# Six row buffers instead of four and five block buffers instead of seven in a segment-sum kernel

## The chip, the cores and the metric

The kernel runs on one core of one Trainium2 chip. The metric is the device time of one execution in microseconds (us). Three runs took 1654.48, 1656.57 and 1658.29 us; their median, 1656.57 us, is the time before.

## What is computed

One layer of a graph network with a residual and a layer norm. There are 6250 nodes with 128 features and 206250 edges with 128 features, and all values are float32:

```python
agg  = segment_sum(edge_attr, src, num_segments=6250)      # sum of the edges of each node
h    = concatenate([x, agg], axis=1) @ W1 + b1             # 256 -> 256
out  = h @ W2 + b2                                         # 256 -> 128
y    = x + out
return (y - mean(y)) / sqrt(var(y) + 1e-5)                 # over the 128 features
```

The edges are in no order of `src`, so nearly all of the time goes into the segment sum. W1 and W2 are multiplied together once, at the start.

## The kernel before

The nodes are cut into 42 buckets of 149 nodes. The kernel first writes each edge, as a record of 129 words (128 features and the node's number in its bucket), to a place in a scratch tensor in HBM, `bounce`, in which the edges of a bucket stand together; then it reads `bounce` back in **blocks** of 512 records and sums each block into the accumulator `acc` of its bucket. There are 526 blocks.

Records come into `bounce` in two ways.

- **Row groups.** 324 groups of 384 edges are loaded (`data`), sorted by bucket on TensorE (`sort(g)`, lines 1270 to 1274, 36 matmuls), and copied by ScalarE from PSUM into a row buffer, three copies a group (lines 668 to 670). GpSimd then scatters the buffer with one indirect DMA (line 570). VectorE prepares the operands of the sort: `place` (line 1024) and half of the bytes (line 1017); it makes those of group g only when the sort of group g-3 is done. The row buffers are `rows[:, g % RSLOTS]`. ScalarE may overwrite one when its scatter has landed: `if g >= RSLOTS: act.wait_ge(*landed_before(g))`, just ahead of line 668. RSLOTS is 4.
- **Raw tiles.** The other 642 tiles of 128 edges skip the sort. They are loaded into `raw` and GpSimd scatters each with an indirect DMA of its own (line 560). GpSimd's order is fixed in the code: row group g, then the raw tiles that a table (`tiles_after`) gives to g, none up to group 23, 12 for ten groups up to group 86, 17 for ten after that, and at the end the 164 that are left after the last row group. So GpSimd issues 966 scatters in one fixed sequence.

**Blocks.** SyncE loads block n with `load_block(n)`; its wait and its issue are

```python
if n >= BLKS:
    sp.wait_ge(block_done, n - BLKS + 1)
row = sp.value_load(block_row[0:1, n:n + 1], ...)
sp.dma_start(blk[:, n % BLKS, :], bounce[bass.ds(row, P), :])   # line 492
```

so a load waits until TensorE has finished the block that last used its buffer, n-7 with BLKS at 7. VectorE makes a one-hot matrix of the block's node numbers (`make_onehot`, line 1032; two such buffers, so that of block n waits for block n-2 on TensorE), TensorE multiplies it with the block (`sum_block`, line 1251; 8 matmul records a block in the trace), and VectorE adds the result to `acc` (line 1041). The blocks start at group 86: TensorE's order is sort(g), sum of block g-86, sort(g+1), and so on; SyncE issues the load of block g-82 in its step g, behind the load of `data` (line 437, waits for the sorts) and at times of `raw` (line 445, waits for a scatter of raw tiles to land). Blocks 238 to 525, which are left after the last sort, follow each other directly.

A block can be read only when all records of its part of `bounce` have landed, so `load_block` has gates (lines 485 and 488). With this data, the load of block 247 waits for all 324 row scatters, that of block 283 for 492 of the raw tiles, and that of block 406 for all 642. After block 525, TensorE multiplies `acc` by the joined weights, and VectorE and ScalarE normalise and store the result.

Of the kernel before, what the change touches and what calls it, by code (L numbers as in the profile page):

```python
# [5 lines left out]
def bass_segment_sum_resnorm_kernel(nc, x, src, edge_attr, w1, b1, w2, b2, out):  # L6
# [65 lines left out]

    LG = 2
    LSLOTS = 4
    RSLOTS = 4
    SORTS = 3
    BSLOTS = 12
    BLKS = 7
    BANKS = 4
    LR = 2  # L80
    RLOADS = 4
# [40 lines left out]
    def tiles_after(g):  # L122
        slow, fast = max(0, min(g, BLOCK_FROM) - RAW_FROM + 1), max(0, g - BLOCK_FROM)
        return min((12 * slow + 17 * fast) // 10, TILES)
# [23 lines left out]
    with ExitStack() as ctx:  # L148
        ctx.enter_context(nc.allow_non_contiguous_dma(reason="b1 as a column, chunk starts"))

        def sb(name, shape, dt):
            return ctx.enter_context(nc.sbuf_tensor(name, shape, dt))
# [4 lines left out]
        def sem(name):  # L157
            return ctx.enter_context(nc.semaphore(name))
# [25 lines left out]
        place = sb("place", [P, SORTS, T, S], bf16)  # L184
        rows = sb("rows", [P, RSLOTS, RW], f32)
        half_cols = NB * BC // 2
# [5 lines left out]
        starts = sb("starts", [P, 2, NB, BATCH], f16)  # L192
        blk = sb("blk", [P, BLKS, RW], f32)
        src_i = pool_w[:, 0:COLS].bitcast(i32)
# [108 lines left out]
        starts_loaded = [sem(f"starts_loaded{i}") for i in range(2)]  # L303
        landed = [sem(f"landed{i}") for i in range(RSLOTS)]
        block_loaded = [sem(f"block_loaded{i}") for i in range(BLKS)]
        stored = sem("stored")
# [107 lines left out]
        def landed_before(g):  # L414
            return landed[g % RSLOTS], DMA * (g // RSLOTS)

# [3 lines left out]
        def _(sp):  # L420
# [58 lines left out]
            def load_block(n):  # L479
                if n == 0:  # L480
                    sp.wait_ge(blocks_ready, 2 * len(LISTS))
                for j in range(SEGS):
                    if n == (AFTER[j - 1] if j else 0):
                        for i in range(RSLOTS):
                            sp.wait_ge(landed[i], DMA * len(range(i, min((j + 1) * BATCH, Y), RSLOTS)))
                        for i in range(RLOADS):
                            if j >= BATCHES:
                                sp.wait_ge(raw_landed[i], DMA * LT * len(range(i, (LOADS_A, LOADS_R)[j - BATCHES], RLOADS)))
                if n >= BLKS:
                    sp.wait_ge(block_done, n - BLKS + 1)  # L490
                row = sp.value_load(block_row[0:1, n:n + 1], min_val=0, max_val=(BLOCKS - 1) * P)
                sp.dma_start(blk[:, n % BLKS, :], bounce[bass.ds(row, P), :]).then_inc(block_loaded[n % BLKS], DMA)

# [14 lines left out]
        def _(pool):  # L508
# [57 lines left out]
            for g in range(Y):  # L566
                if g % BATCH == 0:
# [3 lines left out]
                    out=bounce[:, :], out_offset=bass.IndirectOffsetOnAxis(ap=row_at[:, g:g + 1], axis=0),  # L571
                    in_=rows[:, g % RSLOTS, :], in_offset=None).then_inc(landed[g % RSLOTS], DMA)
                for n in range(tiles_after(g - 1), tiles_after(g)):
# [158 lines left out]
        def _(dve):  # L732
# [294 lines left out]
            def make_onehot(n):  # L1027
                dve.wait_ge(block_loaded[n % BLKS], DMA * (n // BLKS + 1))
                if n >= 2:
                    dve.wait_ge(block_done, n - 1)  # L1030
                keys = blk[:, n % BLKS, :].rearrange("p (k c) -> p k c", c=DW)[:, :, D:DW]
                nc.vector.tensor_tensor(onehot[:, n % 2, :, :], node_iota[:, :].unsqueeze(1).to_broadcast([P, C, W]),  # L1032
                                        keys.to_broadcast([P, C, W]), ALU.is_equal).then_inc(onehot_ready, 1)
# [319 lines left out]
```

## Time and profile before

The profile is of one execution on the chip. Its own time is 1649.21 us, 7.4 us under the median of the three timed runs; its span (first to last instruction) is 1647.6 us.

| | |
|---|---|
| time, median of 3 runs | 1656.57 us |
| profiled execution: time, span | 1649.21 us, 1647.6 us |
| mean granted clock of TensorE | 0.959 of full speed |
| busy: TensorE, VectorE, GpSimd, ScalarE | 1481.1, 1319.4, 1049.7, 786.1 us |
| instructions: row scatters, raw scatters, block loads | 324, 642, 526 |
| moved by DMA | 408.92 MB, 248 GB/s over the span |

A busy engine is not yet the bound. The views used here say of each engine what ended its idle time, and how long after its issue a transfer's data was used. Times within the trace are us from the start of the span; durations in a timeline are us.

### The profile page before, as it was taken

How to read it: one execution, taken by the hardware profiler on the slowest of the kernel's cores; microseconds unless marked ns; L12 is line 12 of the kernel's file. 1: busy time of each engine (PE TensorE's matmuls, PEld its weight loads, DVE VectorE, ACT ScalarE, POOL GpSimd, SP SyncE). 2: the span in 40 equal slices, each digit the busy share in tenths (PEclk: the TensorE clock that was granted, in tenths of full speed). 3: DMA queues.
4: the chain of work that ended last, by engine and by line, in shares of the span. 5: the costliest groups of instructions: out<-in, count | busy, mean ns of one | idle time of the engine just before them, and what ended most of it. 6: DMA issues, size and time to landing. Idle time of an engine off the chain costs nothing.

```text
span 1647.6 us, 49830 instructions
## 1 busy us (share of the span) xinstructions
PE 1481.1 (90%) x16835; PEld 1350.7 (82%) x16835; DVE 1319.4 (80%) x3655; ACT 786.1 (48%) x2166; POOL 1049.7 (64%) x1014
## 2 busy tenths in 40 slices
PE   7479999889899999899999989998888999949996
PEld 3368888779799988899988889888887888839996
DVE  9879887989877878987987777776656888839887
ACT  6368787676465566566556556554440000000005
POOL 1233677877777777777777777777777777740000
PEclk9689999899999999999999999999999999979998
DMA  9774666678788888888888888888878999948882
GB/s 324 274 253 143 181 199 186 202 237 268 253 258 271 270 259 264 260 264 261 271 265 263 256 277 271 260 258 254 267 233 268 314 310 312 324 128 230 232 231 79
DMA packets 348014, 408.92 MB, mean 248 GB/s; under 512 B 30099, under 2 KB 237074, under 8 KB 347634
## 3 DMA queue, kind: packets, MB, share of 16 engines
q1 hardware_dynamic: 278182, 259.10, 53.4%
q0 software_dynamic: 48144, 133.61, 22.1%
q10 hardware_dynamic: 21436, 13.03, 2.7%
q8 instruction: 136, 2.23, 0.6%
q14 instruction: 116, 0.95, 0.2%
HBM read 252.47 MB, written 153.16 MB: 246 GB/s over the span
## 4 chain that ended last, share of the span: by engine, by line
POOL 39%; PE 25%; issue 16%; DMA 8%; DVE 6%; ACT 5%; POOLq 1%; DVEq 0%; SPq 0%; ACTq 0%
POOL bounce L560 28%; POOL bounce L570 11%; PE p_sort L1251 8%; DMA bounce<-rows,row_at 7%; PE p_sort L1272 3%; PE p_sort L1274 3%; PE p_sort L1270 3%; PE p_y L1251 1%; ACT arena L642 1%; ACT rows L670 1%; ACT rows L669 1%; PE p_raw L1251 1%; PE p_y L1310 1%; DVE place L1024 1%; PE p_last L1270 1%
## 5 line engine op out<-in xcount | busy, mean ns | idle before, releaser
L560 POOL DMA_INDIRECT bounce<-raw,raw_at x642 | 675.2, 1052 | 195.7 <-issue 195.1
L1274 PE MATMUL p_sort<-byte,place 128*128 128x128 bf16 x3888 | 693.6, 220 | 0.0
L1272 PE MATMUL p_sort<-byte,place 128*128 128x128 bf16 x3888 | 693.4, 220 | 0.0
L1032 DVE TENSOR_TENSOR onehot<-node_iota,blk 128x596 f32<-128x596 f32 x526 | 409.4, 778 | 199.8 <-PE p_y L1251 92.2
L1270 PE MATMUL p_sort<-data,place 128*128 128x129 bf16 x2907 | 523.3, 224 | 14.2 <-DVE byte L1017 13.0
L570 POOL DMA_INDIRECT bounce<-rows,row_at x324 | 350.5, 1082 | 150.9 <-issue 78.5
L1272 PEld LDWEIGHTS p_sort<-byte,place 128*128 128x128 bf16 x3888 | 384.4, 99 | 8.0
L1274 PEld LDWEIGHTS p_sort<-byte,place 128*128 128x128 bf16 x3888 | 378.8, 97 | 0.0
L1251 PE MATMUL p_sort<-onehot,blk 128*128 128x149 f32 x2304 | 338.4, 300 | 41.9 <-DVE onehot L1032 36.4
L1251 PEld LDWEIGHTS p_sort<-onehot,blk 128*128 128x128 f32 x2304 | 309.6, 192 | 70.8 <-DMA blk<-bounce 32.3
L1024 DVE TENSOR_SCALAR place<-slot_iota,slot_f 128x512 bf16<-128x512 f16 x972 | 307.9, 371 | 23.9 <-PE p_sort L1274 20.8
L668 ACT CAST rows<-p_last 128x129 bf16<-128x129 f32 x324 | 100.0, 309 | 438.9 <-DMA bounce<-rows,row_at 321.7
L1270 PEld LDWEIGHTS p_sort<-data,place 128*128 128x128 bf16 x2907 | 284.9, 98 | 24.3 <-issue 17.2
L670 ACT CAST rows<-p_sort 128x512 uint16<-128x512 f32 x324 | 245.6, 758 | 0.0
L1270 PE MATMUL p_last<-data,place 128*128 128x129 bf16 x969 | 184.8, 224 | 53.3 <-ACT rows L668 52.6
L669 ACT CAST rows<-p_sort 128x387 bf16<-128x387 f32 x324 | 195.8, 604 | 0.0
L635 ACT ACTIVATE byte<-data 128x384 bf16<-128x384 uint8 x323 | 174.7, 541 | 1.9 <-DVE c L799 1.9
L1017 DVE CAST byte<-data 128x384 bf16<-128x384 uint8 x323 | 174.7, 541 | 0.0
L1251 PE MATMUL p_y<-onehot,blk 128*128 128x149 f32 x952 | 153.7, 305 | 0.0
L1251 PE MATMUL p_raw<-onehot,blk 128*128 128x149 f32 x952 | 151.1, 301 | 0.0
L1270 PEld LDWEIGHTS p_last<-data,place 128*128 128x128 bf16 x969 | 94.6, 98 | 61.9 <-ACT rows L668 61.4
L1251 PEld LDWEIGHTS p_y<-onehot,blk 128*128 128x128 f32 x952 | 132.8, 195 | 6.5 <-issue 4.9
(218 smaller groups left out, 1340.6 us busy)
## 6 DMA issues: line engine op xcount, KB each, us to landing
blk<-bounce SPq DMA_DIRECT2D x526, 258.0 KB
data<-in_edge_attr_dram SPq DMA_DIRECT2D x161, 384.0 KB
raw<-in_edge_attr_dram SPq DMA_DIRECT2D x82, 384.0 KB
bounce<-zeros SPq DMA_DIRECT2D x5, 2064.0 KB, 19.2
bounce<-raw,raw_at POOLq DMA_INDIRECT x642
raw<-in_edge_attr_dram ACTq DMA_DIRECT2D x25, 384.0 KB
bounce<-zeros SPq DMA_DIRECT2D x22, 258.0 KB, 4.3
bounce<-zeros POOLq DMA_DIRECT2D x21, 258.0 KB, 4.6
```

The lines of the kernel that those rows point to most:

```text
L560: pool.indirect_dma_start(out=bounce_e[:, :], out_offset=bass.IndirectOffsetOnAxis(ap=raw_at[:, n:n + 1], axis=0), in_=raw[:, n // T % RGR ...
L570: pool.indirect_dma_start(out=bounce[:, :], out_offset=bass.IndirectOffsetOnAxis(ap=row_at[:, g:g + 1], axis=0), in_=rows[:, g % RSLOTS, : ...
L635: nc.scalar.activation(byte1[:, g % SORTS, :, :], tile_of(g)[:, :, 0:D].bitcast(u8)[:, :, 1::4], ACT.Copy, scale=256.0).then_inc(byte1_rea ...
L669: nc.scalar.copy(to[:, 0:(C - 1) * DW].bitcast(bf16)[:, 1::2], p_sort[g % 2][:, 0:(C - 1) * DW])
L670: nc.scalar.copy(to.rearrange("p (k c) -> p k c", c=DW)[:, :, 0:D].bitcast(u16)[:, :, 0::2], p_sort[g % 2][:, 512:512 + C * D].rearrange(" ...
L1017: nc.vector.tensor_copy(byte0[:, g % SORTS, :, :], tile_of(g)[:, :, 0:D].bitcast(u8)[:, :, 0::4]).then_inc(byte0_ready, 1)
L1024: nc.vector.tensor_scalar(place[:, g % SORTS, t, :], slot_iota[:, :, :].rearrange("p k r -> p (k r)"), slot_f[:, g * T + t:g * T + t + 1], ...
L1032: nc.vector.tensor_tensor(onehot[:, n % 2, :, :], node_iota[:, :].unsqueeze(1).to_broadcast([P, C, W]), keys.to_broadcast([P, C, W]), ALU. ...
L1251: last = nc.tensor.matmul(p_block(n), lhsT=blk[:, n % BLKS, k * DW:k * DW + D], rhs=onehot[:, n % 2, k, :], start=(k == 0), stop=(k == C - 1))
L1270: nc.tensor.matmul(upper(g, k), lhsT=lhsT, rhs=tile[:, t, :].bitcast(bf16)[:, 1::2], start=(t == 0), stop=(t == T - 1))
L1272: nc.tensor.matmul(lower(g, k), lhsT=lhsT, rhs=byte1[:, g % SORTS, t, :], start=(t == 0), stop=False)
L1274: last = nc.tensor.matmul(lower(g, k), lhsT=lhsT, rhs=byte0[:, g % SORTS, t, :], start=False, stop=(t == T - 1))
```

## The change

Two constants:

```diff
-    RSLOTS = 4
+    RSLOTS = 6
     SORTS = 3
     BSLOTS = 12
-    BLKS = 7
+    BLKS = 5
```

A row buffer and a block buffer have the same size (128 partitions of 2064 bytes), so the memory in use stays the same. ScalarE's copy of group g now waits for the scatter of group g-6 instead of g-4, and the load of block n waits for the sum of block n-5 instead of n-7. The semaphores `landed` and `block_loaded`, one for each buffer, become six and five. No engine gets an instruction more or less, and their order stays the same; the one memset that clears the row buffers (line 541, on GpSimd) covers 128x3096 words instead of 128x2064.

## Rows read from the trace of the kernel before

**Rows 1.** Busy us by stretch: TensorE, weight loads, VectorE, ScalarE, GpSimd; clock, DMA, GB/s.

```profile
core 0: us, PE busy (x) PEld busy (x) DVE busy (x) ACT busy (x) POOL busy (x), PEclk, DMA share, GB/s
700.00:800.00 100.00, 95.83 (x1248) 90.70 (x1245) 80.98 (x252) 60.68 (x167) 77.14 (x76) 0.97 0.84 264
1300.00:1400.00 100.00, 93.86 (x644) 85.08 (x644) 84.17 (x162) 2.62 (x13) 77.29 (x75) 1.00 0.97 310
1500.00:1550.00 50.00, 49.54 (x348) 45.77 (x347) 44.90 (x87) 0.00 (x0) 0.00 (x0) 1.00 0.83 230
```

**Rows 2.** Waits, whole span: who for whom, total us, times, longest.

```profile
ACT rows L668 <- DMA bounce<-rows,row_at: 321.7, 154, 8.4
...
POOL bounce L570 <- ACT rows L670: 63.5, 65, 3.8
...
POOL arena L544 <- PE p_sort L1160: 38.8, 1, 38.8
```

**Rows 3.** Waits between 100 and 200 us.

```profile
POOL bounce L570 <- ACT rows L670: 52.4, 29, 3.8
...
ACT rows L668 <- DMA bounce<-rows,row_at: 8.4, 1, 8.4
```

**Rows 4.** Waits between 400 and 700 us.

```profile
ACT rows L668 <- DMA bounce<-rows,row_at: 109.8, 53, 5.5
...
POOL bounce L570 <- ACT rows L670: 3.7, 12, 0.3
```

**Rows 5.** ScalarE's timeline, group 4: start, us, instruction, idle before and releaser.

```profile
103.44 0.31 ACT L668 CAST rows<-p_last 128x129 bf16<-128x129 f32 x1 [8.41 <-DMA bounce<-rows,row_at]
```

**Rows 6.** VectorE's timeline at the same place: `place` of group 8.

```profile
105.06 1.07 DVE L1024 TENSOR_SCALAR place<-slot_iota,slot_f 128x512 bf16<-128x512 f16 x3 [5.69 <-PE p_sort L1274]
```

**Rows 7.** SyncE's timeline, 84 to 113 us: x, then the data of group 8.

```profile
86.27 0.99 SPq L476 DMA_DIRECT2D arena<-in_x_dram  x1
...
88.19 24.56 SPq L437 DMA_DIRECT2D data<-in_edge_attr_dram  x4
```

**Rows 8.** The memset of the row buffers: min/median/max ns, first and last start.

```profile
L541 POOL MEMSET rows<- x1: 1809/1809/1809, 5.6 to 5.6; 128x2064 f32 x1
```

**Rows 9.** SyncE's own waits between 1240 and 1470 us.

```profile
SPq L488 <- DMA bounce<-raw,raw_at: 26.0, 2, 18.5
```

**Rows 10.** SyncE's timeline: loads of blocks 247, 248, 404, 406 and 407.

```profile
1246.11 0.33 SPq L492 DMA_DIRECT2D blk<-bounce  x1
1247.21 0.33 SPq L492 DMA_DIRECT2D blk<-bounce  x1
...
1438.51 0.33 SPq L492 DMA_DIRECT2D blk<-bounce  x1
...
1467.02 0.33 SPq L492 DMA_DIRECT2D blk<-bounce  x1
1468.12 0.33 SPq L492 DMA_DIRECT2D blk<-bounce  x1
```

**Rows 11.** VectorE's timeline: one-hots of blocks 247, 248, 404, 405, 406, 407, 525.

```profile
1249.00 0.78 DVE L1032 TENSOR_TENSOR onehot<-node_iota,blk 128x596 f32<-128x596 f32 x1 [5.10 <-DMA blk<-bounce]
...
1251.72 0.78 DVE L1032 TENSOR_TENSOR onehot<-node_iota,blk 128x596 f32<-128x596 f32 x1 [1.23 <-DMA blk<-bounce]
...
1444.01 0.78 DVE L1032 TENSOR_TENSOR onehot<-node_iota,blk 128x596 f32<-128x596 f32 x1 [0.43 <-DMA blk<-bounce]
...
1445.06 0.77 DVE L1032 TENSOR_TENSOR onehot<-node_iota,blk 128x596 f32<-128x596 f32 x1
...
1469.55 0.78 DVE L1032 TENSOR_TENSOR onehot<-node_iota,blk 128x596 f32<-128x596 f32 x1 [23.38 <-DMA blk<-bounce]
...
1471.25 0.78 DVE L1032 TENSOR_TENSOR onehot<-node_iota,blk 128x596 f32<-128x596 f32 x1 [0.55 <-DMA blk<-bounce]
...
1608.98 0.78 DVE L1032 TENSOR_TENSOR onehot<-node_iota,blk 128x596 f32<-128x596 f32 x1
```

**Rows 12.** The one-hots between 1500 and 1600 us, grouped.

```profile
L1032 DVE TENSOR_TENSOR onehot<-node_iota,blk x87: 771/780/781, 1500.3 to 1599.7; 128x596 f32<-128x596 f32 x87
```

**Rows 13.** VectorE's waits for a block, 1249 to 1446 us: us, times.

```profile
  DMA blk<-bounce: 14.8, 18
```

## The prediction

> **What bounds the kernel now.** I read the table by stretch first, then who waits for whom, stage by stage, then the timelines where the stages meet. The waits of the whole span seem to invite the change: ScalarE stands 321.7 us, in 154 waits, for a row buffer whose scatter has not landed [rows 2]. But a wait is worth only what it makes the next engine wait. The rows go to GpSimd, and between 400 and 700 us, where ScalarE waits 109.8 us for landings, GpSimd waits for rows 12 times and never over 0.3 us [rows 4]: it always has a finished row at hand. Its fixed sequence of 966 scatters is the pacemaker there; ScalarE and TensorE run ahead of it as far as the buffers allow and then stand still, which costs nothing. That GpSimd's busy share is only 77 of 100 us while TensorE's is 95.8 [rows 1] misleads: issue time between scatters isn't counted as busy.
>
> The span falls into four parts. Up to about 200 us GpSimd waits for rows, 52.4 us of them between 100 and 200 [rows 3]. Then it runs without a stop to its last scatter. Its last row scatter opens the gate of block 247, loaded at 1246.11 [rows 10], and its last raw scatter the gate of block 406, loaded at 1467.02 after SyncE has waited up to 18.5 us for it [rows 9, 10]. Between them lies what I call the **contended tail** (blocks 247 to 405, one-hots from 1249.00 to 1445.06, 158 periods of 1.24 us [rows 11]) and after them the **clear tail** (blocks 406 to 525). The contended tail has spare time: VectorE stands 23.38 us before block 406 [rows 11]. The clear tail has none: it runs at 100/87 = 1.15 us a block [rows 12] to the last one-hot at 1608.98, and 38.6 us of other work follow to the end of the span.
>
> **Six row buffers: a gain of some 4 us at the start.** In the steady stage the two more buffers let ScalarE run further ahead of an engine that never waits: zero, and GpSimd's own queue is the cover. They count once, where GpSimd waits for rows. Its first scatter has to wait for the zeroing of `bounce`, and with four buffers full ScalarE stands 8.41 us for the landing of row 0 [rows 5]; that holds up TensorE, and VectorE 5.69 us [rows 6]. With six buffers groups 4 and 5 go on. VectorE, which from there on works almost without a gap, would start group 8 at up to 5.69 us sooner, at 99.4; but the data of groups 8 and 9 is issued only at 88.19, behind the 3.1 MB of x at 86.27 [rows 7]. x and two loads of 0.39 MB are 3.9 MB, and at the 310 GB/s that the busiest stretch shows [rows 1] they take 12.7 us, to 99 at the earliest and some 2.5 us more to land (the landing of block 406's load, below): about 101. So VectorE gains 105.06 - 101 = 4 us (bounds 2 and 5.69). All of GpSimd's later sequence comes that much sooner, and both gates with it. The larger memset is 1.5 x 1.81 us, 0.9 more [rows 8], and lies ahead of a 38.8 us wait of GpSimd [rows 2]: nothing; without that cover it would be 0.9.
>
> **Five block buffers in the stage with sorts: nothing.** There a period (sort and block) is about 3.6 us. A load now starts when block n-5 is done, and VectorE needs it when block n-2 is done, three periods or 10.8 us later; the longest that a row below shows from issue to use is 5.50 us. Behind the waiting load on SyncE stand the loads of `data` and `raw`; the first waits for a later sort anyway, the second has some groups in hand. If the cover failed, the stall would first eat the lead of ScalarE over GpSimd.
>
> **Five block buffers in the tails: here it costs.** Now a buffer goes round this circle: block done; SyncE reads the row number and issues, 1.10 us between two loads that wait for nothing (1467.02 and 1468.12 [rows 10]) less the 0.33 of the issue, so 0.77; landing, from issue to one-hot; one-hot, 0.78 [rows 11]; TensorE, 49.54 us for 348/8 = 43.5 blocks, 1.14 [rows 1]. Without the landing that is 2.69 us, and the period can't be below (2.69 + landing)/buffers. The landing is read from one-hots that waited for their block [rows 10, 11]:
>
> - clear: block 406 1469.55 - 1467.02 = 2.53, block 407 3.13 us;
> - contended (raw loads and scatters share the DMA engines, share 0.97 [rows 1]): block 247, just after a pause, 2.89, block 248 4.51, block 404 5.50 us.
>
> *Clear tail.* With 3.13, the one that had others in flight, the circle is 5.82 us: with seven buffers 0.83 a block, far under 1.15, with 2.2 us to spare a round; with five 1.164, with nothing to spare. Blocks are used in order, so a late landing now holds up all behind it and an early one gives nothing back. The two rows differ by 0.6; I add a tenth of it and take 1.23 (bounds 1.15, no change, and 1.29, twice the addition).
>
> *Contended tail.* With 2.89, 4.51 and 5.50 the floor is 1.12 (then the present 1.24 stays), 1.44 and 1.64. I take 4.51, the middle one, with the same kind of allowance: 1.46. That seven buffers run out here too, 18 waits of 14.8 us in all [rows 13], says that landings over 7 x 1.24 - 2.69 = 6 us exist already.
>
> *Sum*, on the profile's span. First one-hot of block 247 at 1249.0 - 4 = 1245.0. The raw scatters end 4 us sooner, so contention ends at about 1463; by then (1463 - 1245)/1.46 = 149.3 periods are done, and block 406 is not reached: its gate is open when SyncE comes to it, and the spare 23 us are used up. Of 278 periods 128.7 are left, at 1.23: 158.3 us. The last one-hot is at 1245 + 218 + 158.3 = 1621.3 instead of 1608.98: **12.3 us later**. Added to the median (the profiled run lies 7.4 us under it, before and presumably after): 1656.6 + 12.3 = 1668.9, 0.7% slower.
>
> **Rivals.** (a) *Landings get shorter with fewer loads in flight*, to about 2.9 as in block 247's row, and both tails keep their pace: only the 4 us are left, 1652.6, faster. For it: with five buffers fewer loads share the engines, and the clear tail uses only 0.83 of them. Against it: the raw traffic that made 4.51 of the second load after a pause stays, and GpSimd's pace fixes it.
> The Trainium skill, in "DMA: Bandwidth & Descriptors", section "Latency and other measured facts", speaks for (a): most of a transfer's fixed cost is the memory's answer, and "Lighter HBM load → smaller fixed cost". By that rule the time is the 1652.6 of (a); the trace bears it out between the tails (2.53 and 3.13 against 4.51 and 5.50), not yet within one.
> (b) *Half of it*: periods of 1.38 and 1.18. (1463 - 1245)/1.38 = 158; block 406 just meets its gate, 120 periods at 1.18 are 141.6, the last one-hot comes at 1604.6 plus what the loads need to refill, 2 to 4 us: 1608, no change, 1656.
> (c) *Landings stay at 5.50 in the contended tail*: 1.64 gives 133 periods to 1463, 145 at 1.29 are 187: 1650, 41 us later, 1698.
> (d) *ScalarE's 321.7 us were on the path after all.* TensorE would then win part of its 5 idle us in 100 [rows 1] over 850 us, some 40 us, against the 12 lost above: about 1629. Against it stands GpSimd, which never waits over 0.3 us [rows 4].
>
> **How the numbers follow.** The forecast, 4 to 25 us slower, gets 0.64; (c) and what lies between it and the forecast 0.11; (b) 0.10; (a) 0.12; (d) 0.03. About 0.2%, or 3.3 us, is what a measurement of this kernel can tell from no change. So slower 0.75, same 0.10, faster 0.15. The range must leave out no more than 2 in 10: from 1652 (which takes in (a)) to 1686 (a period of 1.55 in the contended tail: 140.6 + 137.4 periods, the last one-hot at 1632 to 1638).
>
> **What would show it.** GpSimd's waits for rows between 100 and 200 us fall by about 4 us, and its last scatter comes at about 1460 instead of 1464; ScalarE's wait at group 4 is gone and a smaller one stands at group 6. SyncE waits for TensorE's sum (line 491) in nearly every load of both tails; VectorE's waits for blocks grow from 14.8 us to some 45 in the contended tail, and the 23.38 us before block 406 vanish. TensorE's matmul records per 50 us in the clear tail fall from 348 to about 325. It is wrong if the one-hots of the clear tail stay at 87 per 100 us, or if the 23 us gap before block 406 is still there.

## The result, and the profile after

The changed kernel takes 1672.12 us (median of four runs, 1670.87 to 1676.43), the kernel before beside it 1655.53 (four runs, 1647.71 to 1658.29): a ratio of 1.0129, with a 95% interval from 1.0101 to 1.0157. It is slower by more than the 0.2% that can be told apart. The profiled execution took 1676.43 us, its span is 1674.8, 27.2 more than the 1647.6 of before.

Where these 27.2 us lie, one-hot by one-hot (before from [rows 11], after from VectorE's timeline below):

| stretch | before, us | after, us | difference |
|---|---|---|---|
| start to the one-hot of block 247 | 1249.00 | 1243.28 | -5.72 |
| block 247 to block 405, 158 periods | 196.06 (1.241 each) | 238.40 (1.509) | +42.34 |
| block 405 to block 406 | 24.49 | 1.05 | -23.44 |
| block 406 to block 525, 119 periods | 139.43 (1.172) | 153.40 (1.289) | +13.97 |
| last one-hot to the end of the span | 38.6 | 38.6 | 0.0 |

VectorE's timeline of the changed kernel at those blocks (247, 405, 406, 525), and the one-hots between 1500 and 1600 us, grouped:

```profile
1243.28 0.78 DVE L1032 TENSOR_TENSOR onehot<-node_iota,blk 128x596 f32<-128x596 f32 x1 [6.04 <-DMA blk<-bounce]
...
1481.68 0.78 DVE L1032 TENSOR_TENSOR onehot<-node_iota,blk 128x596 f32<-128x596 f32 x1
...
1482.73 0.77 DVE L1032 TENSOR_TENSOR onehot<-node_iota,blk 128x596 f32<-128x596 f32 x1
...
1636.13 0.78 DVE L1032 TENSOR_TENSOR onehot<-node_iota,blk 128x596 f32<-128x596 f32 x1
```

```profile
L1032 DVE TENSOR_TENSOR onehot<-node_iota,blk x78: 771/779/781, 1500.2 to 1599.2; 128x596 f32<-128x596 f32 x78
```

Block 406 follows 405 without any wait; before, VectorE stood there for 23.38 us. In the clear tail 78 blocks are done in 100 us, and were 87 [rows 12]. The table by stretch, which answers to [rows 1], shows who does less work in a given time:

```profile
core 0: us, PE busy (x) PEld busy (x) DVE busy (x) ACT busy (x) POOL busy (x), PEclk, DMA share, GB/s
700.00:800.00 100.00, 92.65 (x1213) 87.13 (x1213) 80.26 (x248) 61.21 (x169) 77.77 (x73) 0.98 0.82 259
1300.00:1400.00 100.00, 78.35 (x504) 71.19 (x504) 66.15 (x127) 2.62 (x13) 77.26 (x74) 0.95 0.87 267
1500.00:1550.00 50.00, 45.86 (x313) 41.32 (x312) 40.91 (x79) 0.00 (x0) 0.00 (x0) 1.00 0.73 202
```

GpSimd's part is nearly the same in the first two stretches (73 and 74 instructions, 76 and 75 before). TensorE and VectorE have lost a fifth of their work between 1300 and 1400 us, and the DMA engines carry 267 GB/s where they carried 310: no engine is busier, each waits for another. The chain of waits, followed back from the end of the changed kernel, names the new member:

```profile
POOL 33%; PE 21%; DMA 16%; issue 15%; DVE 9%; ACT 4%; SPq 2%; POOLq 1%; DVEq 0%; ACTq 0%
POOL bounce L560 20%; POOL bounce L570 12%; DMA blk<-bounce 10%; PE p_sort L1251 8%; DMA bounce<-raw,raw_at 3%; PE p_sort L1272 3%; PE p_sort L1274 3%; PE p_sort L1270 2%; DVE onehot L1032 2%; SPq L491 1%; DMA bounce<-rows,row_at 1%; ACT arena L642 1%; PE p_y L1251 1%; DVE place L1024 1%; PE p_raw L1251 1%
```

Before, the landing of block loads was not among the fifteen lines that the chain named; here it is 10% of the span. The raw scatters (line 560) fall from 28 to 20%: the chain now leaves GpSimd at the last row scatter and runs through the block circle from there on, where before it stayed on GpSimd to the last raw scatter.

In the two tails (1230 to 1460 and 1460 to 1675 us) the waits are, of VectorE for a block and of SyncE for TensorE's sum:

```profile
DVE onehot L1032 <- DMA blk<-bounce: 48.6, 40, 6.0
...
SPq L491 <- PE p_sort L1251: 54.5, 57, 3.2
```

```profile
DVE onehot L1032 <- DMA blk<-bounce: 17.8, 32, 1.6
...
SPq L491 <- PE p_sort L1251: 19.2, 40, 1.7
```

VectorE's 14.8 us of [rows 13] have become 48.6 in the contended tail. The clear tail, which went through at 87 blocks in 100 us, now has 17.8 us of waits for blocks, and SyncE stands there 40 times.

At the start, ScalarE's copy of group 4 has no wait any more (it starts at 95.85 instead of 103.44 [rows 5]), a smaller one stands at group 6, and VectorE's `place` of group 8 waits for its data and no longer for a sort:

```profile
95.85 0.30 ACT L668 CAST rows<-p_last 128x129 bf16<-128x129 f32 x1
...
107.51 0.30 ACT L668 CAST rows<-p_last 128x129 bf16<-128x129 f32 x1 [2.75 <-DMA bounce<-rows,row_at]
```

```profile
104.23 0.91 DVE L1024 TENSOR_SCALAR place<-slot_iota,slot_f 128x512 bf16<-128x512 f16 x3 [3.93 <-DMA data<-in_edge_attr_dram]
```

In the steady stage (400 to 700 us) ScalarE's wait for landings, 109.8 us before [rows 4], is down to 37.3; in its place SyncE waits 146.6 us (76.5 before) for raw scatters ahead of its loads of `raw` (line 445):

```profile
ACT rows L668 <- DMA bounce<-rows,row_at: 37.3, 19, 4.2
```

```profile
SPq L445 <- DMA bounce<-raw,raw_at: 146.6, 22, 9.3
```

### The profile page after: what moved, and what is told of

Same layout as the page of the kernel before. It is cut to its first block, busy times and chain, and to the rows that moved or that the text cites. A ratio compares the mean times of both kernels' runs of the same rounds, so it can differ in the third digit from the quotient of the medians.

```text
span 1674.8 us, 49839 instructions
## 1 busy us (share of the span) xinstructions
PE 1485.6 (89%) x16835; PEld 1353.6 (81%) x16835; DVE 1313.9 (78%) x3655; ACT 790.7 (47%) x2166; POOL 1048.5 (63%) x1014
## 4 chain that ended last, share of the span: by engine, by line
POOL 33%; PE 21%; DMA 16%; issue 15%; DVE 9%; ACT 4%; SPq 2%; POOLq 1%; DVEq 0%; ACTq 0%
POOL bounce L560 20%; POOL bounce L570 12%; DMA blk<-bounce 10%; PE p_sort L1251 8%; DMA bounce<-raw,raw_at 3%; PE p_sort L1272 3%; PE p_sort L1274 3%; PE p_sort L1270 2%; DVE onehot L1032 2%; SPq L491 1%; DMA bounce<-rows,row_at 1%; ACT arena L642 1%; PE p_y L1251 1%; DVE place L1024 1%; PE p_raw L1251 1%
## 5 line engine op out<-in xcount | busy, mean ns | idle before, releaser
L570 POOL DMA_INDIRECT bounce<-rows,row_at x324 | 342.3, 1057 | 148.4 <-issue 82.5
L1251 PE MATMUL p_sort<-onehot,blk 128*128 128x149 f32 x2304 | 348.9, 303 | 68.5 <-DVE onehot L1032 64.6
L1251 PEld LDWEIGHTS p_sort<-onehot,blk 128*128 128x128 f32 x2304 | 315.6, 195 | 101.8 <-DMA blk<-bounce 57.8
L1024 DVE TENSOR_SCALAR place<-slot_iota,slot_f 128x512 bf16<-128x512 f16 x972 | 302.4, 366 | 23.8 <-PE p_sort L1274 17.5
L607 ACT COPY raw<-key_f 128x6 f32<-128x6 f32 x107 | 21.5, 204 | 339.5 <-DMA bounce<-raw,raw_at 339.3
```

Of the source, the lines that this page charges most:

```text
L570: pool.indirect_dma_start(out=bounce[:, :], out_offset=bass.IndirectOffsetOnAxis(ap=row_at[:, g:g + 1], axis=0), in_=rows[:, g % RSLOTS, : ...
L1024: nc.vector.tensor_scalar(place[:, g % SORTS, t, :], slot_iota[:, :, :].rearrange("p k r -> p (k r)"), slot_f[:, g * T + t:g * T + t + 1], ...
L1251: last = nc.tensor.matmul(p_block(n), lhsT=blk[:, n % BLKS, k * DW:k * DW + D], rhs=onehot[:, n % 2, k, :], start=(k == 0), stop=(k == C - 1))
```

## The experiments

Theory: the five block buffers cost what is lost, through the circle block done, row number read, load issued, landed, one-hot, sum; the six row buffers give a little at the start. Rivals: the row buffers do the harm (GpSimd or the raw loads collide with something new), the two parts work on each other, or the tail is bound by something other than the number of buffers, such as the transfers themselves.

**One half alone: five block buffers.**

```diff
-    BLKS = 7
+    BLKS = 5
```

> Five block buffers, but four row buffers as before. Theory (five block buffers lengthen both tails, the row buffers only win about 4 us at the start): slower than before by the 16.6 us of the change and the 4 us that the row buffers no longer win, 1672 to 1678; periods of the contended tail near 1.51 and of the clear tail near 1.29 us as in the changed kernel. Rival (the row buffers do the harm: ScalarE and TensorE run further ahead, SyncE waits longer for raw scatters to land, and loads come late): then five block buffers alone cost little, 1654 to 1660, and the clear tail stays near 1.15 us.

1679.28 us against 1649.01: 1.0191, from 1.0168 to 1.0213; 1672 to 1678 us were expected. This half carries the whole loss, and more. (In this and all later runs the kernel before, run beside, took 1648 to 1650 us, less than the 1655.53 us above, on which the expected times were built; the ratios are what can be compared.)

**The other half alone: six row buffers.** Memory is too short for six and seven, so the zeros that clear `bounce` at the start are taken from the last block buffer, which no load uses by then.

```diff
-    RSLOTS = 4
+    RSLOTS = 6
...
-        zeros = sb("zeros", [P, RW], f32)
...
+        zeros = blk[:, BLKS - 1, :]
```

> Six row buffers with all seven block buffers; the room is found by letting the source of the zeros lie in the last block buffer, which no load uses before the zeroing is over. Theory: only the early gain is left, 1649 to 1653; SyncE's waits for raw scatters between 400 and 700 us stay near 147 us as in the changed kernel (they were 76.5) and cost nothing; the tails are as before the change. Rival (the row buffers do the harm): 1665 or more.

1641.44 us, 0.9953 (0.9934 to 0.9971), a larger gain than the 4 us expected. The product of the two halves is 0.9953 x 1.0191 = 1.0143, and the whole change measured 1.0129 with an interval that holds it: they add up and don't work on each other. Of some 1650 us the rows give 7.7 (4.8 to 11), the blocks cost 31.5 (28 to 35). The tail of this kernel is that of before, gap and all; its one-hot of block 406 and the group of the clear tail:

```profile
1461.97 0.78 DVE L1032 TENSOR_TENSOR onehot<-node_iota,blk 128x596 f32<-128x596 f32 x1 [23.63 <-DMA blk<-bounce]
```

```profile
L1032 DVE TENSOR_TENSOR onehot<-node_iota,blk x87: 771/780/781, 1499.6 to 1599.1; 128x596 f32<-128x596 f32 x87
```

Its SyncE waits 146.8 us for raw scatters in the steady stage, as the changed kernel's does, and it is faster than before: that wait costs nothing that shows in the time.

**One buffer more.** Six of each, `zeros` as before.

```diff
-    BLKS = 5
+    BLKS = 6
```

> Six block buffers, six row buffers. Theory (a circle that every buffer goes round, so a floor of circle time over buffers): the clear circle is 5 x 1.29 = 6.4 us in the changed kernel, over six 1.07, under the 1.15 that VectorE allows: the clear tail is back at 1.15 to 1.18; the contended circle 5 x 1.51 = 7.5, over six 1.26 to 1.30, so block 405 is done before the gate of block 406 opens, and the time is that of seven buffers less the early gain, 1650 to 1656. Rival (each buffer taken away costs the same, a share of the DMA rate): half of the 20 us, 1660 to 1664.

1646.39 us, 0.9972 (0.995 to 0.9994). The clear tail is nearly back (85 blocks in 100 us), the contended one is between (141 one-hots from 1250 to 1440 us; 122 with five, 153 before), and of the gap ahead of block 406 5.97 us are left:

```profile
1468.98 0.78 DVE L1032 TENSOR_TENSOR onehot<-node_iota,blk 128x596 f32<-128x596 f32 x1 [5.97 <-DMA blk<-bounce]
```

So one buffer more takes away nearly all of the loss while the transfers stay what they were. In the clear tail they could not be the bound in any case: there the changed kernel's DMA engines are less busy (0.73) than those of before (0.83 [rows 1]).

**Half a us less in the circle, five buffers.** SyncE reads the row number ahead of its wait for TensorE and not behind it. Nothing else is changed; the number of buffers stays at five.

```diff
+                row = sp.value_load(block_row[0:1, n:n + 1], min_val=0, max_val=(BLOCKS - 1) * P)
                 if n >= BLKS:
                     sp.wait_ge(block_done, n - BLKS + 1)
-                row = sp.value_load(block_row[0:1, n:n + 1], min_val=0, max_val=(BLOCKS - 1) * P)
```

> The changed kernel, but SyncE reads a load's row number before it waits for the buffer, so that some 0.6 us (0.77 less what is left behind the wait) leave the circle. Theory: periods shrink by 0.6/5 = 0.12 us, to about 1.39 in the contended and 1.17 in the clear tail; block 406 then about meets its gate, and the time falls to 1650 to 1658. Rival (the tails are bound by the rate of the DMA engines with fewer transfers in flight, and SyncE's part is not in the circle): landing grows by what SyncE saves, and the time stays within 4 us of 1672.

1649.62 us, 0.9993 (0.9976 to 1.0009): the loss is gone, with the buffers of the changed kernel. Its clear tail:

```profile
L1032 DVE TENSOR_TENSOR onehot<-node_iota,blk x85: 771/780/781, 1499.7 to 1598.9; 128x596 f32<-128x596 f32 x85
```

This is the sharpest of the runs. It touches one step of the circle, outside of transfers and buffers, and the tails follow: in the profiles, from the one-hot of block 247 to that of block 525 they take 368.28 us, 392.85 in the changed kernel and 359.98 before. (Its block 247 is also 8 us sooner than the changed kernel's; that lies ahead of the tails, and nothing shows that the edit made it.) Means over the blocks of the clear tail, worked out from the record of each load's issue and landing and from the one-hots, show the step itself:

| us | issue to landing | landing to one-hot | one-hot to issue of block n+5 | sum | sum / 5 |
|---|---|---|---|---|---|
| five buffers | 3.17 | 0.31 | 2.98 | 6.46 | 1.29 |
| five buffers, row number read early | 3.1 | 0.39 | 2.44 | 5.93 | 1.19 |

0.54 us is gone from one step, the circle is shorter by as much, and the period, a fifth of it, by 0.10. At 1.19 the circle is still a little longer than the 1.15 that the other engines need.

**The same edit where the circle is not the bound.** Six row buffers, seven block buffers (`zeros` as in the kernel of one half), early read.

> Six row buffers, all seven block buffers (the source of the zeros lies in the last block buffer) and the row number read before the wait for the buffer. Theory: with seven buffers the circle (6.4 us in the clear tail) is not the limit, 0.92 against 1.15 us, so the early read wins nothing in the clear tail; in the contended one it takes away part of the 14.8 us that VectorE waited there, which only widens the spare time ahead of the gate of block 406. Time as with six rows and seven blocks, 0.993 to 0.997 of before. Rival (SyncE's 1.10 us a load is itself the pace of the clear tail): the clear tail falls under 1.13 us and the time to 0.99 of before.

1642.20 us against 1650.24, 0.9952 (0.9932 to 0.9971); without the early read it was 0.9953. With seven buffers the half microsecond is worth nothing, as the circle's slack of some 2 us a round says.

**What makes the contended landings long.** The changed kernel, but ScalarE's 25 loads of raw tiles in the tail bring 2 words a partition instead of 768. The raw rows are then not the right ones; number and order of the scatters stay.

```diff
-                    act.dma_start(raw[:, at * LR:(at + 1) * LR, :, 0:D],
-                                  edges_v[:, MAIN + j * LT:MAIN + (j + 1) * LT, :].rearrange(
-                                      "p (g t) f -> p g t f", t=T)).then_inc(raw_loaded[at], DMA)
+                    act.dma_start(raw[:, at * LR, 0, 0:2],
+                                  edges_v[:, MAIN + j * LT, 0:2]).then_inc(raw_loaded[at], DMA)
```

> The changed kernel, but the 25 loads of raw tiles that ScalarE issues after the last sort bring 2 words a partition instead of 768, so their data is wrong; the raw scatters stay. Theory (the landing of a block is longer in the contended tail because raw loads share the DMA engines): the contended period falls from 1.51 to between 1.29 (that of the clear tail) and 1.40 us, block 405 is done near the gate of block 406, and the time is 1652 to 1664. Rival (the scatters, not the loads, make the landing long, or it is long whatever runs beside): the period stays over 1.45 us and the time at 1668 to 1676.

One run: 1651.26 us, where the changed kernel has 1672.12. The stretch from 1250 to 1440 us, first of the changed kernel, then of this one:

```profile
1250.00:1440.00 190.00, 149.90 (x980) 135.61 (x978) 127.57 (x244) 4.64 (x23) 147.32 (x141) 0.96 0.87 267
```

```profile
1250.00:1440.00 190.00, 167.86 (x1133) 149.55 (x1132) 148.79 (x284) 4.57 (x23) 146.41 (x144) 1.00 0.85 249
```

GpSimd scatters as before (141 and 144), and 142 blocks are done instead of 122. The mean from issue to landing, over the block loads issued in this stretch, falls from 4.19 to 3.45 us, against 3.1 in the clear tail: two thirds of what contention adds comes from the loads of raw tiles. The rest stays where the scatters are; no run took them away. The rate fell by only 18 GB/s, as 20 more blocks were loaded in the same time.

**The start: what holds group 8 once the row buffers don't.** The changed kernel with the transfer of x moved on SyncE from ahead of the groups' loads into its step for group 5, behind the data of groups 8 to 11.

```diff
-            sp.wait_ge(y0_cleared, 1)
-            sp.dma_start(y0[:, 0:NT, :], x_v).then_inc(x_loaded, DMA)
-            sp.dma_start(y0[0:NREST, NT, :], x[P * NT:NODES, :]).then_inc(x_loaded, DMA)
...
+                if g == 5:
+                    sp.wait_ge(y0_cleared, 1)
+                    sp.dma_start(y0[:, 0:NT, :], x_v).then_inc(x_loaded, DMA)
+                    sp.dma_start(y0[0:NREST, NT, :], x[P * NT:NODES, :]).then_inc(x_loaded, DMA)
```

> The changed kernel, but SyncE issues the load of x, 3.1 MB, in its step 5, behind the data of groups 8 to 11, instead of ahead of them. Theory (in the start the data of group 8, behind x, takes back part of the gain of the six row buffers): VectorE's wait for data at group 8, 3.9 us in the changed kernel, is gone, and the row of group 8 is copied about 3 us sooner than the 113.3 us there; the time is 1 to 4 us lower, not more than a single run can tell. Rival (the landing of row 0 sets group 6 and all behind it): group 8 is copied no sooner than 112.5 us.

One run: 1662.53 us. The row scatter of group 24, the first that leaves the start's disorder behind, in the changed kernel and in this one (line numbers are one higher here):

```profile
166.76 0.96 POOL L570 DMA_INDIRECT bounce<-rows,row_at  x1 [1.68 <-ACT rows L670]
```

```profile
162.67 0.96 POOL L571 DMA_INDIRECT bounce<-rows,row_at  x1 [1.67 <-ACT rows L671]
```

4.1 us sooner; before, it came at 168.6. One profile each would be little, but all six with six row buffers and x ahead of the groups' loads have this scatter at 165.9 to 167.0, and the three with six row buffers and x later at 162.4 to 163.1. The place named in the prediction, the data of group 8 behind x, did bind. The time of the one run, 9.6 us below the changed kernel's median, is more than the 1 to 4 us expected and more than these 4.1.

**Six rows, seven blocks, x later.** The two gains together.

> Six row buffers, all seven block buffers (the source of the zeros lies in the last block buffer), and the load of x issued in SyncE's step 5, behind the data of groups 8 to 11. Theory (the start is worth what it gives GpSimd's sequence, and that gain reaches the end because both gates follow it): 4 us less than six rows and seven blocks alone, as the row of group 24 was scattered 4.1 us sooner with x later (162.7 against 166.8 us): 0.991 to 0.995 of before. Rival (the 4 us are lost again on the way, in GpSimd's slower scatters): 0.995 to 0.998.

1635.93 us against 1648.38, 0.9922 (0.9895 to 0.9949): faster than the kernel before and the changed one. Its interval overlaps that of six rows and seven blocks alone (0.9934 to 0.9971), so by time alone the second gain is likely and not certain.

**A question on the side: why some scatters are long.** A scatter of 128 rows takes 0.96 us, some 15% of them about 1.5. Since GpSimd's sequence is the pacemaker for 1300 us, it was worth four kernels. Two of them take from VectorE's addition of a block what could disturb GpSimd: the register read (the sum is always added at the first column, so that it lands in the wrong place), and its width (8 of 149 words are added).

```diff
-                at = dve.value_load(block_at[0:1, n:n + 1], min_val=0, max_val=PAD)
...
-                here = acc[:, bass.ds(at, W)]
+                here = acc[:, 0:W]
```

> The kernel before (four rows, seven blocks), but every block is added to the first 149 words of the accumulator, so that VectorE reads no place from a register and the sums land in the wrong nodes. A side question: scatters on GpSimd take 0.96 us or, one in eight, about 1.5, and the time between the first and last of them differs from run to run. Theory A (the register read ahead of the add is what they collide with): scatters over 1.2 us between 430 and 1100 us fall from 76 to under 15, and the last scatter comes 20 to 40 us sooner. Theory B (they collide with the one-hot or the add itself): still 60 to 90 of them.

```diff
-                here = acc[:, bass.ds(at, W)]
-                nc.vector.tensor_tensor(here, here, p_block(n), ALU.add).then_inc(block_added, 1)
+                here = acc[:, bass.ds(at, 8)]
+                nc.vector.tensor_tensor(here, here, p_block(n)[:, 0:8], ALU.add).then_inc(block_added, 1)
```

> The kernel before, but VectorE adds only the first 8 of 149 words of each block, so the sums are wrong. Theory (the add is what a scatter of 1.5 us collides with): scatters over 1.2 us between 430 and 1100 us fall from 76 to under 35. Rival (the one-hot): 60 to 90 of them.

Of the scatters between 430 and 1100 us, 76 are longer than 1.2 us in the kernel before, 78 with the fixed place, 79 with the short addition (1653.87 and 1642.12 us, one run each). The addition is not the cause. The one-hot was next: a quarter of it is made, 149 of 596 words (the other three quarters of a buffer stay as blocks 0 and 1 left them).

```diff
-                keys = blk[:, n % BLKS, :].rearrange("p (k c) -> p k c", c=DW)[:, :, D:DW]
-                nc.vector.tensor_tensor(onehot[:, n % 2, :, :], node_iota[:, :].unsqueeze(1).to_broadcast([P, C, W]),
-                                        keys.to_broadcast([P, C, W]), ALU.is_equal).then_inc(onehot_ready, 1)
+                K1 = C if n < 2 else 1
+                keys = blk[:, n % BLKS, :].rearrange("p (k c) -> p k c", c=DW)[:, 0:K1, D:DW]
+                nc.vector.tensor_tensor(onehot[:, n % 2, 0:K1, :], node_iota[:, :].unsqueeze(1).to_broadcast([P, K1, W]),
+                                        keys.to_broadcast([P, K1, W]), ALU.is_equal).then_inc(onehot_ready, 1)
```

> The kernel before, but VectorE makes only the first quarter of each one-hot from block 2 on (149 of 596 words), so the sums are wrong. The side question again, what the scatters of about 1.5 us collide with. Theory (the one-hot): scatters over 1.2 us between 430 and 1100 us fall from 76 to under 35 and the last scatter comes 15 us sooner or more. Rival (the add behind it): as many as before, 60 to 90.

17 long scatters instead of 76, and 519 in the same 670 us instead of 496 (GpSimd's row of the stretch from 430 to 1100 us: busy, instructions, clock, DMA share, GB/s; before and then this kernel):

```profile
430.00:1100.00 670.00, 519.15 (x496) 0.98 0.84 264
```

```profile
430.00:1100.00 670.00, 511.86 (x519) 1.00 0.87 277
```

It took 1588.66 us in its one run, but a kernel that skips three quarters of the one-hots is faster in the tails too, so that time is no price of the scatters.

**The one-hot in pieces.** The fastest kernel above, with the one-hots of blocks 0 to 237 (`EARLY` is 238) made in four instructions of 149 words, all of the work done.

```diff
-                nc.vector.tensor_tensor(onehot[:, n % 2, :, :], node_iota[:, :].unsqueeze(1).to_broadcast([P, C, W]),
-                                        keys.to_broadcast([P, C, W]), ALU.is_equal).then_inc(onehot_ready, 1)
+                Q = 1 if n < EARLY else C
+                for k in range(0, C, Q):
+                    last = nc.vector.tensor_tensor(onehot[:, n % 2, k:k + Q, :],
+                                                   node_iota[:, :].unsqueeze(1).to_broadcast([P, Q, W]),
+                                                   keys[:, k:k + Q, :].to_broadcast([P, Q, W]), ALU.is_equal)
+                last.then_inc(onehot_ready, 1)
```

> The version with six row buffers, seven block buffers and x later, with the one-hots of blocks 0 to 237 made in four instructions of 149 words each instead of one of 596. Theory (a scatter of 1.5 us is one that a long one-hot holds up, and pieces let it through): few scatters over 1.2 us between 430 and 1100 us, under 30, and the last scatter 10 to 30 us sooner than at 1449 us; time 0.975 to 0.988 of before. Rival (it is the amount of VectorE's one-hot work, not the length of an instruction): 60 or more such scatters, and VectorE, with some 0.2 us more work a block, leaves the time at 0.99 or above.

1623.91 us against 1648.58: 0.9862 (0.9802 to 0.9922), the lowest ratio of the kernels that do all of the work; the interval still touches that of the kernel without the split. 37 long scatters are left of that kernel's 72 (under 30 were expected), and the last raw scatter starts at 1439.36; without the split it starts at 1448.95.

## Why the prediction was right, and where its sizes were off

**Direction held, and the mechanism of the block buffers.** 1668.9 us were forecast, 1672.12 measured, inside the range; slower was the likeliest case. That the time came within 3 us is in part luck, since both terms of the sum, with opposite signs, were put at about half. Step by step:

- *GpSimd is the pacemaker, and more row buffers give nothing in the steady stage.* The first held, the second up to about 1080 us: ScalarE's wait between 400 and 700 us fell to a third, and GpSimd's instructions between 430 and 1100 us are 496 in the kernel before and in that with six row buffers alone. From row group 280 on, the last 160 us of the stage, the zero was wrong (see the row buffers' worth, below). Rival (d), ScalarE's 321.7 us on the path, falls: it put some 40 us on them, and six row buffers alone gave 7.7.
- *Six row buffers, some 4 us at the start.* The mechanism held, and half of the size: group 4 without a wait, one at group 6, the data behind x as the next limit, which the later x showed. But that data, put at 101 us, which is where it lands before (101.17), lands at 104.21 after the change; what delays it is not shown. So VectorE starts group 8 at 104.23 instead of 105.06, a gain of 0.8 us where the prediction had 4 with a lower bound of 2. It starts it at 103.81 with rows alone and at 104.65 with six of each. And the scatter of group 24 comes 1.8 us sooner (2.0 with rows alone). GpSimd's waits for rows between 100 and 200 us went from 52.4 [rows 3] to 44.3, twice the 4 us told, in good part because its first scatter starts 5.6 us later in this profile. That the last raw scatter starts at 1460.12 instead of 1463.82, 3.7 us sooner and nearly the 4 forecast, is luck: the other half came later along GpSimd's sequence, where the prediction had zero.
- *What the rows are worth in time was mis-sized.* 7.7 us (4.8 to 11) measured against 4. In the profile of rows alone the last raw scatter is 7.6 us sooner (1456.24 against 1463.82), and the gain beyond the start lies in one stretch, from the scatter of row group 280 to that of the last, group 323. It takes 158.3 to 161.0 us in the four kernels with four row buffers and whole one-hots (159.6 before), and 151.6 to 154.3 in all eight with six row buffers and whole one-hots (152.2 after the change, 151.6 with rows alone), and GpSimd waits there for rows never over 0.3 us in either. The scatters themselves are shorter: of the 116 in this stretch 20 to 26 are longer than 1.2 us with four row buffers, 9 to 14 with six. What makes a scatter long is shown in the last section.
- *Five buffers in the stage with sorts: nothing.* Held: with blocks alone the last raw scatter starts at 1463.2, where it was.
- *The spare time ahead of block 406 is used up.* Held to the letter: 23.38 us before, none after.
- *The circle.* Its parts held: a mean landing of 3.17 in the clear tail where 3.13 was put. **The allowance was too small in both tails.** In the clear one 0.06 was added to 1.164, and 78 one-hots in 100 us make 1.28, so half of what was needed. In the contended one only 0.02 was added to 1.44 (the "same kind of allowance" would have been 0.06), and 122 in 190 us make 1.56. The means say what is missing in the clear tail: 2.69 + 3.17 = 5.86 us were counted, 6.46 measured. From the landing to the one-hot 0.31 us pass that the sum left out (a hand-over, or the block ahead still being made), and from the one-hot to the next issue 2.98 where 2.69 was put. Together they are 0.60 us a circle, or 0.12 a block. In the contended tail the same two steps take 0.46 and 3.12, and the landing 4.19, less than the 4.51 put: 7.77 us, or 1.55 a block. The single landing that was read there was too long, and hid a part of what the sum left out.
- *The sum.* By its own steps with the measured periods, (1460.1 - 1243.3)/1.557 = 139 periods lie in the contended tail, and 139 at 1.28 in the clear one are 178 us: the last one-hot at 1638 (1636.13 measured, 1621.3 forecast). So the blocks cost 31.5 us where the prediction had 12.3 + 4 = 16.3, and the rows gave back 7.7 where it had 4. The forecast time is only 3 us off, but as a ratio it was 1668.9/1656.57 = 1.0074, and 1.0129 was measured (1.0101 to 1.0157): the loss is nearly twice what was told. The profiles overstate it in their turn: 27.2 us between the spans, 16.6 between the medians, since the changed kernel's profiled run is 4.3 us above its median and that of before 6.3 below the 1655.53 run beside it.

**Rival (a), shorter landings with fewer loads in flight,** was half true. Landings in the contended tail did fall: of the loads issued between 1250 and 1440 us the mean is 4.74 us before, 4.38 with six buffers, 4.19 with five. By the rule that the prediction quoted from the Trainium skill ("DMA: Bandwidth & Descriptors", section "Latency and other measured facts") that is the direction to expect, and the traces agree with the direction here; no run tells the memory's answer from the sharing of the DMA engines. But 0.55 us less per landing does not make up for two buffers fewer: for the old pace of 1.24 a circle of five may last 6.2 us, and what is not landing already takes 3.6. In the clear tail nothing fell (3.18 and 3.17).

**The checks.** SyncE was to wait in nearly every load of both tails. It waited in 57 of the some 140 loads of the first and in 40 of as many of the second. A late landing holds up all blocks behind it; these have landed by then and go through at TensorE's pace, SyncE issues their successors with hardly a wait, and the next late one ends the run. VectorE's timeline shows the rhythm, here in the contended tail: after a wait, five one-hots (two of them shown) 0.9 to 1.4 us apart, and then the next wait:

```profile
1266.70 0.78 DVE L1032 TENSOR_TENSOR onehot<-node_iota,blk 128x596 f32<-128x596 f32 x1 [1.82 <-DMA blk<-bounce]
1267.75 0.77 DVE L1032 TENSOR_TENSOR onehot<-node_iota,blk 128x596 f32<-128x596 f32 x1
...
1274.99 0.78 DVE L1032 TENSOR_TENSOR onehot<-node_iota,blk 128x596 f32<-128x596 f32 x1 [2.35 <-DMA blk<-bounce]
```

A period worked out from single rows of one landing misses that; a mean over whole circles holds it. TensorE's records (313 per 50 us; some 325 forecast) and VectorE's waits (48.6 us; some 45 forecast) came near.

**What stays open.** Why scatters and one-hots collide less often from row group 280 on when there are six row buffers. The number of one-hots in that stretch is the same (47 before and with rows alone), so it must be their timing against the scatters that differs. The traces show that what releases them changes. Between 1090 and 1230 us VectorE waits for TensorE before, and for landing blocks with six row buffers alone:

```profile
DVE onehot L1032 <- PE p_y L1251: 22.9, 15, 4.0
DVE onehot L1032 <- PE p_raw L1251: 17.4, 17, 2.9
```

```profile
DVE onehot L1032 <- DMA blk<-bounce: 40.4, 18, 4.3
```

That this other timing is what spares the scatters is not shown; no run holds it apart. Elsewhere on GpSimd's sequence single profiles differ by as much without a cause that can be named: from group 24 to the last raw scatter it took 1295.2 us before, 1289.6 with rows alone, 1293.3 after the change, and 1280.0 in the kernel with the early row number.

## What to carry to other kernels

In this kernel ring buffers were enough when (wait to issue + landing + use) divided by their number stayed below the period of the slowest engine, with some 0.3 us to spare for each of two hand-overs in the circle: at 5.86/5 against 1.15 there is no spare, and the lack shows as one to two per cent of the kernel. A register read that stands between a wait and the issue which the wait guards belongs ahead of the wait; with no slack in the ring that was worth about as much as a buffer. And a long wait in the list (here 321.7 us of ScalarE) says little of what more buffers will bring: the gain was 7.7 us, some 2 of them at the start, where GpSimd waited for rows. Most of the rest came where GpSimd waited for no row, by shorter scatters. Such a gain stands in no list of waits; only the durations of the pacemaker's own instructions show it.

## What the runs showed of the hardware

VectorE's one-hot slows GpSimd's scatters. In the changed kernel's trace, around two one-hots (VectorE's rows first, then GpSimd's):

```profile
711.03 0.77 DVE L1032 TENSOR_TENSOR onehot<-node_iota,blk 128x596 f32<-128x596 f32 x1
...
724.28 0.78 DVE L1032 TENSOR_TENSOR onehot<-node_iota,blk 128x596 f32<-128x596 f32 x1
```

```profile
711.08 1.59 POOL L560 DMA_INDIRECT bounce<-raw,raw_at  x1 [0.30 <-issue]
712.98 0.96 POOL L560 DMA_INDIRECT bounce<-raw,raw_at  x1 [0.30 <-issue]
...
724.35 1.55 POOL L570 DMA_INDIRECT bounce<-rows,row_at  x1 [0.30 <-ACT rows L670]
726.20 0.96 POOL L560 DMA_INDIRECT bounce<-raw,raw_at  x1 [0.30 <-issue]
```

A scatter that starts 0.05 or 0.07 us after a one-hot has begun takes about 0.6 us longer, nearly the length of the one-hot; the next one has its 0.96 again. Each of the 76 long scatters of the kernel before lies over a one-hot, of the 360 under 1.0 us only a third do. That the one-hot is the cause, and not only a neighbour, is shown by the kernel that shortens it (17 long ones) and by the one that cuts it in four (37, with the same work). The addition, which reads one operand from SBUF and one from PSUM, had no such effect.

The Trainium skill, in "SBUF — State Buffer", section "Who interferes with whom", says that a VectorE instruction with two inputs in SBUF contends with a GpSimd instruction that reads SBUF. The traces fit it: the one-hot compares two SBUF tensors, and a scatter reads its list of rows from there; that this read is what is held up is not shown. The same section infers that such a `tensor_tensor` leaves the making of descriptors alone; the 76, 17 and 37 long scatters speak against taking that for these indirect scatters as a whole.

The other surprise is the price of 0.54 us for a row number read between wait and issue, of 1.10 us from one load to the next.
